# Mixture of experts in a cross-attention layer: all experts for every token, or sorted rows for seven of eight groups

## The edit

Groups 0 to 6 no longer run all experts. Their tokens form two chunks (groups 0 to 2 and 3 to 6). When the router of a chunk's last group is done, VectorE and one TensorE step (RK) count and rank the tokens of each expert; each expert gets whole tiles of 128 places. GpSimd writes each token's row twice, by indirect DMA, to its two places in DRAM (scatter, RS). Then units of two tiles are worked off, 10 for the first chunk and 12 for the second: load of the rows (TL), transpose (TX), first layer with bias (TU, one fp32 matmul of 512 columns for a tile), Gelu, transpose (TH), second layer with bias (TD), store (TS). The expert of a tile is read by TensorE into a register, and the weights are addressed by it. At the end two rows per token are gathered by indirect DMA (MG) and added with their weights (MC). Group 7 stays dense, its first layer now in fp32. The high/low split of weights and tokens is gone, and the order of all steps is a new fixed list.

The core of the diff (buffers, semaphores, bias preparation and constants are cut):

```diff
+CHUNKS = ((0, 1, 2), (3, 4, 5, 6))
+DENSE = (7,)
+CHUNK_OF = {g: c for c, groups in enumerate(CHUNKS) for g in groups}
+ROWS = [GT * len(groups) for groups in CHUNKS]
+FIRST = [GT * groups[0] for groups in CHUNKS]
+UNITS = [-(-(2 * rows + E - 1) // 2) for rows in ROWS]
...
+STEPS = """
+FW0 KK0 LR0 KV0 LN0 KK0.1 KV0.1 LX0 LR1 LS0 LE0 LS0.1 LP0 KV1 LE0.1 LN1 LP0.1 KK2 KV1.1 LX1 LR2 LT0 LS1 LT0.1
...
+CV6.1 TX0.6 CO6 RX5 CT6 RL5 RE5 CW6 SE7 RT5 TD0.4 SE7.1 CN6 RG5 SV7 RX6 SE7.2 RD5 RL6 TL0.8 RE6 RT6 RG6 SV7.1
+TX0.7 SE7.3 RD6 TU0.6 SV7.2 RK1 RS1 TH0.5 TU0.7 RS1.1 RS1.2 TL0.9 SV7.3 TS0.3 TD0.5 TX0.8 TH0.6 TS0.4 TD0.6
+TX0.9 TH0.7 TU0.8 TS0.5 TS0.6 TD0.7 TS0.7 SO7 RS1.3 TH0.8 TU0.9 RS1.4 RS1.5 RS1.6 RS1.7 ST7 TD0.8 TH0.9 SW7
+TD0.9 SN7 TL1 TX1 TL1.1 TL1.2 TX1.1 TS0.8 TU1 TS0.9 CP7 TX1.2 MG0 TL1.3 TU1.1 TL1.4 TH1 CQ7 CF7 CY7 TU1.2 TD1
+TX1.3 TL1.5 MC0 MO0 MG1 MG2 TH1.1 TU1.3 TD1.1 TX1.4 TH1.2 TU1.4 TS1 TD1.2 TL1.6 TX1.5 TH1.3 TU1.5 TS1.1 TS1.2
+TD1.3 TX1.6 TL1.7 TH1.4 CM7 TX1.7 CM7.1 TD1.4 TL1.8 CX7 MC1 TH1.5 TS1.3 TU1.6 TD1.5 TX1.8 TH1.6 TU1.7 TS1.4
+TS1.5 TD1.6 TL1.9 TX1.9 TL1.10 TH1.7 TU1.8 CZ7 CE7 MO1 TD1.7 CE7.1 TX1.10 TH1.8 CV7 TU1.9 MC2 MO2 TS1.6 TD1.8
+CV7.1 TH1.9 TL1.11 TX1.11 CO7 TS1.7 TU1.10 CT7 TD1.9 CW7 CN7 TH1.10 TS1.8 TS1.9 TU1.11 TD1.10 RX7 TH1.11 RL7 RE7
+TD1.11 RT7 RG7 MU7 MU7.1 TS1.10 TS1.11 MG3 RD7 RC7 RB7 MD7 MG4 MU7.2 MC3 MO3 MD7.1 MU7.3 MG5 MD7.2 MU7.4 MC4 MO4
+MG6 MD7.3 MU7.5 MC5 MD7.4 MU7.6 MD7.5 MO5 MU7.7 MC6 MD7.6 MD7.7 DN7 MO6 DO7
...
-        w1_high = sb("w1_high", [P, E, FF], F32R)
-        w1_low = sb("w1_low", [P, E, FF], F32R)
+        w1_sb = sb("w1_sb", [P, E, FF])
...
+        x_d = [nc.dram_tensor(f"x_d{c}", [2 * n * P, D], F32, kind="Internal").ap() for c, n in enumerate(UNITS)]
+        y_d = [nc.dram_tensor(f"y_d{c}", [2 * n * P, D], F32, kind="Internal").ap() for c, n in enumerate(UNITS)]
...
+            sp.dma_start(w1_sb[:, :, :], w1.rearrange("e d f -> d e f")).then_inc(ld_w1, 16)
+            sp.wait_ge(bias_zero, 1)
+            zeros = hid[:, :, :].rearrange("p k f -> p (k f)")
+            for c, n in enumerate(UNITS):
+                for first in range(0, 2 * n, 16):
+                    tiles = min(16, 2 * n - first)
+                    sp.dma_start(x_d[c][first * P:(first + tiles) * P].rearrange("(p k) d -> p (k d)", p=P),
+                                 zeros[:, 0:tiles * D]).then_inc(x_zero, 16)
...
+            def load_rows(c, u):
+                sp.wait_ge(scattered[c], 32 * ROWS[c])
+                last = unit_before(c, u)
+                if last:
+                    wait_small_full(sp, SMALL0["TX", *last])
+                k = unit_turn[c, u] % 2
+                sp.dma_start(x_rows[:, k], x_d[c][2 * u * P:(2 * u + 2) * P].rearrange("(k p) d -> p k d", p=P)).then_inc(
+                    rows_loaded[k], 16)
+            def store_rows(c, u):
+                wait_small_free(sp, SMALL0["TD", c, u])
+                k = unit_turn[c, u] % 2
+                sp.dma_start(y_d[c][2 * u * P:(2 * u + 2) * P].rearrange("(k p) d -> p k d", p=P), y_rows[:, k]).then_inc(
+                    y_stored[k], 16)
...
+            def scatter(c, i):
+                pool.wait_ge(sorted_ready, sort_turn["RK", c, 0] + 1)
+                pool.wait_ge(x_zero, X_ZERO)
+                for k in range(2):
+                    pool.indirect_dma_start(
+                        x_d[c], bass.IndirectOffsetOnAxis(ap=place_u[:, k, FIRST[c] + i:FIRST[c] + i + 1], axis=0),
+                        xs[:, FIRST[c] + i, :], None).then_inc(scattered[c], 16)
+            def gather(g):
+                c, n = CHUNK_OF[g], sum_turn["MC", g, 0]
+                last = unit_turn[c, UNITS[c] - 1]
+                for k in range(2):
+                    pool.wait_ge(y_stored[k], 16 * ((last - k) // 2 + 1))
+                if n > 1:
+                    pool.wait_ge(summed, n - 1)
+                for t in range(GT):
+                    for k in range(2):
+                        tile = g * GT + t
+                        pool.indirect_dma_start(
+                            picked[:, n % 2, t, k, :], None, y_d[c],
+                            bass.IndirectOffsetOnAxis(ap=place_u[:, k, tile:tile + 1], axis=0)).then_inc(
+                                gathered[n % 2], 16)
...
+                if kind == "TX":
+                    k, last = unit_turn[g, i] % 2, unit_before(g, i)
+                    if last:
+                        wait_big_full(act, BIG0["TU", *last])
+                    copy_small(n, rowsT[:, k, :], 2 * P)
+                if kind == "TU":
+                    k, last = unit_turn[g, i] % 2, unit_before(g, i)
+                    if last:
+                        wait_big_full(act, BIG0["TH", *last])
+                    wait_big_full(act, m)
+                    nc.scalar.activation(hid[:, k, :], big[m % NB][:, :], ACT.Gelu).then_inc(big_free[m % NB], 1)
+                if kind == "TH":
+                    last = unit_before(g, i, 1)
+                    if last:
+                        wait_small_full(act, SMALL0["TD", *last])
+                    wait_big_full(act, m)
+                    nc.scalar.copy(hidT[:, :], big[m % NB][:, :]).then_inc(big_free[m % NB], 1)
+                if kind == "TD":
+                    k = unit_turn[g, i] % 2
+                    if unit_turn[g, i] > 1:
+                        act.wait_ge(y_stored[k], 16 * (unit_turn[g, i] // 2))
+                    copy_small(n, y_rows[:, k].rearrange("p k d -> p (k d)"), 2 * D)
...
+                if g in DENSE:
+                    step(nc.vector.tensor_tensor(w_2, e2, w_1, ALU.mult))
+                    nc.vector.tensor_tensor(eq1, eq1, col(w_1), ALU.mult)
+                    step(nc.vector.tensor_tensor(eq2, eq2, col(w_2), ALU.mult))
+                    nc.vector.tensor_tensor(comb[:, :, :], eq1, eq2, ALU.add).then_inc(comb_ready, 1)
+                else:
+                    nc.vector.tensor_tensor(w_2, e2, w_1, ALU.mult)
+                    c = CHUNK_OF[g]
+                    nc.vector.tensor_tensor(chosen[:, g * GT + c:(g + 1) * GT + c, :], eq1, eq2, ALU.add).then_inc(chosen_ready, 1)
...
+            def sort_places(c):
+                n, rows = SMALL0["RK", c, 0], ROWS[c]
+                tiles = slice(FIRST[c], FIRST[c] + rows)
+                many = 2 * UNITS[c]
+                wait_small_full(dve, n)
+                rank = small[n % NS][:, 0:rows * E].rearrange("p (t e) -> p t e", e=E)
+                total = small[n % NS][:, rows * E:(rows + 1) * E]
+                tiles_of, base, end, begin = (need[:, k, :] for k in range(4))
+                step(nc.vector.tensor_tensor(more[:, :, 0:rows], total.unsqueeze(2).broadcast_to([P, E, rows]),
+                                             count_p[:, 0:rows].unsqueeze(1).broadcast_to([P, E, rows]), ALU.is_gt))
+                step(nc.vector.reduce_sum(tiles_of, more[:, :, 0:rows], AX.X))
+                step(nc.vector.tensor_tensor(spread[:, :, :], tiles_of.unsqueeze(1).broadcast_to([P, E, E]), lower[:, :, :],
+                                             ALU.mult))
+                step(nc.vector.reduce_sum(base, spread[:, :, :], AX.X))
+                nc.vector.tensor_tensor(end, base, tiles_of, ALU.add)
+                step(nc.vector.tensor_scalar(begin, base, float(P), None, ALU.mult))
+                nc.vector.tensor_tensor(at[:, 0:rows, :], rank, begin.unsqueeze(1).broadcast_to([P, rows, E]),
+                                        ALU.add).then_inc(small_free[n % NS], 1)
+                step(nc.vector.tensor_tensor(past[:, 0:many, :], count[0:1, 0:many].unsqueeze(2).broadcast_to([1, many, E]),
+                                             end[0:1].unsqueeze(1).broadcast_to([1, many, E]), ALU.is_ge))
+                step(nc.vector.reduce_sum(expert_f[:, 0:many], past[:, 0:many, :], AX.X))
+                nc.vector.tensor_scalar(expert_i[:, c, 0:many], expert_f[:, 0:many], E - 1.0, None, ALU.min)
+                wait_small_free(dve, n)
+                for k in range(2):
+                    step(nc.vector.tensor_tensor(mine[:, 0:rows, :], at[:, 0:rows, :], picks[:, k, tiles, :], ALU.mult))
+                    step(nc.vector.reduce_sum(place[:, k, 0:rows], mine[:, 0:rows, :], AX.X))
+                nc.vector.tensor_copy(place_u[:, :, tiles], place[:, :, 0:rows]).then_inc(sorted_ready, 1)
...
+            def weighted_sum(g):
+                n = sum_turn["MC", g, 0]
+                dve.wait_ge(gathered[n % 2], 16 * 2 * GT * (n // 2 + 1))
+                for k in range(2):
+                    for t in range(GT):
+                        ins = nc.vector.scalar_tensor_tensor(
+                            xs[:, g * GT + t, :], picked[:, n % 2, t, k, :], share[:, k, g * GT + t:g * GT + t + 1],
+                            xs[:, g * GT + t, :], ALU.mult, ALU.add)
+                    if k == 0:
+                        step(ins)
+                ins.then_inc(summed, 1)
+                dve.wait_ge(summed, n + 1)
```

(124 more changed lines are left out.)

190 lines of the change are left out of this document (146 added, 44 removed), and 4 rows, old and new, of the table START.

## What the kernel has to compute

```python
def _moe(x, rw, rb, w1, b1, w2, b2):          # E, K, D, FF = 8, 2, 128, 512
    xf = x.reshape(T, D)                      # T = 2048 tokens
    router_weights = jax.nn.softmax(xf @ rw + rb, axis=-1)
    topw, topi = jax.lax.top_k(router_weights, K)
    topw = jax.nn.softmax(topw, axis=-1)
    combine = jnp.zeros((T, E), xf.dtype).at[jnp.arange(T)[:, None], topi].add(topw)
    h = jax.nn.gelu(jnp.einsum('td,edf->etf', xf, w1) + b1[:, None, :], approximate=False)
    eo = jnp.einsum('etf,efd->etd', h, w2) + b2[:, None, :]
    return jnp.einsum('etd,te->td', eo, combine)

x = _L0_xattn_ref(x, ctx_1024, ...)                   # x + cross-attention, 16 heads of 64
x = _layernorm(x + _attn(x, x, x, ..., True), ...)    # self-attention, causal, 16 heads of 8
x = _layernorm(x + _attn(x, ctx_1024, ctx_1024, ..., False), ...)
x = _layernorm(x + _moe(x, ...), ...)
```

## Where the time went without the edit

| | |
|---|---|
| time, median of 3 runs | 562.1 us (561.23 to 564.28) |
| span of the profiled execution | 563.1 us |
| TensorE matmuls busy (PE) | 510.2 us (91%) |
| VectorE busy (DVE) | 418.7 us (74%) |
| ScalarE busy (ACT) | 278.9 us (50%) |
| GpSimd busy (POOL) | 105.8 us (19%) |
| mean granted TensorE clock | 0.976 of full speed |
| chain that ended last, by engine | PE 59%, DVE 23%, issue 7%, DMA 7% |

### Profiler output for the unedited kernel

One profiled execution on the slowest core, in us unless ns is written; L12 is line 12 of the kernel. 1 busy time (PEld: TensorE's weight loads), 2 busy tenths in 40 slices (PEclk: granted clock), 3 DMA queues, 4 the chain that ended last, 5 costly groups with the idle time before them and its releaser, 6 DMA issues.

```text
span 563.1 us, 11121 instructions
## 1 busy us (share of the span) xinstructions
PE 510.2 (91%) x4336; PEld 425.3 (76%) x4336; DVE 418.7 (74%) x1041; ACT 278.9 (50%) x526; POOL 105.8 (19%) x126
## 2 busy tenths in 40 slices
PE   1988987989897999999998999999999989999895
PEld 1845755557575768997897889789788869989895
DVE  8699989788997878867688687778868676555433
ACT  1324424323551476458538745853873664464542
POOL 5313224220502211113003001300400220000000
PEclk9989999889997999999999999999999999999798
DMA  9930410141141113300430431143042102000000
GB/s 217 283 128 0 99 16 2 30 85 37 37 112 38 39 47 70 72 3 22 104 73 4 101 67 29 33 95 73 4 116 62 21 3 69 15 1 11 1 9 10
DMA packets 65075, 31.55 MB, mean 56 GB/s; under 512 B 15864, under 2 KB 62720, under 8 KB 65024
## 3 DMA queue, kind: packets, MB, share of 16 engines
q1 hardware_dynamic: 60832, 28.75, 21.1%
q10 hardware_dynamic: 4192, 2.10, 1.6%
HBM read 19.30 MB, written 11.53 MB: 55 GB/s over the span
## 4 chain that ended last, share of the span: by engine, by line
PE 59%; DVE 23%; issue 7%; DMA 7%; SPq 3%; ACT 1%; POOL 0%; ACTq 0%; POOLq 0%
PE small L806 31%; PE big L806 23%; PE small L853 3%; DMA ks<-k_d_S 3%; SPq L298 2%; DVE pr L554 2%; DMA pr<-wk_t 2%; DVE l0m L553 2%; DVE w_low L727 1%; PE big L991 1%; DVE l0s L560 1%; DMA k_d_S<-parts_s 1%; PE big L877 1%; DVE w_high L726 1%; DVE oT_s L531 1%
## 5 line engine op out<-in xcount | busy, mean ns | idle before, releaser
L487 ACT ACTIVATE hid<-big,b_sb 128x256 f32<-128x256 f32 x256 | 100.3, 474 | 79.0 <-PE big L806 78.7
L806 PE MATMUL small<-fold_w,hid 128*128 128x128 f32 x1024 | 127.9, 279 | 0.0
L806 PEld LDWEIGHTS small<-fold_w,hid 128*128 128x128 f32 x1024 | 121.0, 194 | 4.1 <-issue 2.4
L712 DVE SCALAR_TENSOR_TENSOR xs<-small,comb,xs 128x128 f32<-128x128 f32 x128 | 39.0, 346 | 56.5 <-PE small L806 56.3
L806 PE MATMUL big<-x_high,w_high 128*128 128x256 f32 x256 | 78.0, 305 | 0.0
L806 PE MATMUL big<-x_high,w_low 128*128 128x256 f32 x256 | 72.2, 282 | 0.0
L806 PE MATMUL big<-x_low,w_high 128*128 128x256 f32 x256 | 72.2, 282 | 0.0
L605 DVE TENSOR_REDUCE negm_s<-big 128x4 f32<-128x1024 f32 (+1 forms) x48 | 56.6, 1217 | 9.8 <-PE big L806 9.5
L463 ACT ACTIVATE pt<-big 128x768 f32<-128x768 f32 x64 | 48.4, 810 | 14.6 <-PE big L806 14.5
L400 POOL TENSOR_SCALAR_AFFINE_SELECT pt<-pt 128x512 f32<-128x512 f32 x64 | 41.3, 648 | 64.7 <-ACT pt L463 62.8
L806 PEld LDWEIGHTS big<-x_high,w_high 128*128 128x128 f32 x256 | 48.7, 190 | 4.1 <-issue 3.3
(11 more groups left out here) (182 smaller groups left out, 878.4 us busy)
## 6 DMA issues: line engine op xcount, KB each, us to landing
qs<-q_d_s SPq DMA_DIRECT2D x8, 384.0 KB, 4.5
ks<-k_d_S SPq DMA_DIRECT2D x16, 192.0 KB, 5.1
qc<-q_d_c SPq DMA_DIRECT2D x8, 384.0 KB, 4.0
hid<-w SPq DMA_DIRECT2D x2, 1024.0 KB, 9.0
q_d_s<-parts_s SPq DMA_DIRECT2D x8, 192.0 KB, 2.1
k_d_S<-parts_s SPq DMA_DIRECT2D x8, 192.0 KB, 2.2
q_d_c<-parts_c SPq DMA_DIRECT2D x8, 192.0 KB, 2.1
q_d_s<-parts_s SPq DMA_DIRECT2D x8, 128.0 KB, 2.1
```

Of the source, the lines that this page charges most:

```text
L487: ins = nc.scalar.activation(hid[:, i % 2, c, :], big[m % NB][:, c * S:(c + 1) * S], ACT.Gelu, bias=b1_sb[:, i * FC + c:i * FC + c + 1])
L712: ins = nc.vector.scalar_tensor_tensor(xs[:, g * GT + t, :], small[n % NS][:, t * D:(t + 1) * D], comb[:, g * GT + t, e:e + 1], xs[:, g * ...
L806: return nc.tensor.matmul(out_, lhsT, rhs, start=start, stop=stop)
```

## A guess before measuring

VectorE was to set the pace up to group 6's router, some 380 us; late units (87), group 7's attention (25), dense group (28) and last norm and store (8) made 528, register loads (20) 548 us, range 508 to 596 us.

## Measured

New time over old: 1.0604, so slower.

| | before | after |
|---|---|---|
| time, median of 4 runs | 562.75 us (561.23 to 564.28) | 597.92 us (593.67 to 599.33) |
| ratio after / before | | 1.0604, 95% interval 1.0545 to 1.0663 |
| span of the profiled execution | 563.1 us | 597.6 us |
| TensorE busy | 510.2 us | 480.6 us |
| mean granted TensorE clock | 0.976 | 0.912 |

What follows compares the result with a forecast made beforehand.

Steps and rivals of the forecast that it cites:

- 140 us of TensorE work by the prediction's count: Sorted experts and dense group: 22 units at 5.1 us take 112 us, the dense group of group 7 takes 28 us.
- up to group 6's router VectorE sets the pace: Start to group 6's router: about 325 of VectorE's 418.7 us, at 88% busy and with the start, some 380 us.
- The 88%: VectorE's busy share assumed up to group 6's router, taken from the early window of before, ahead of the experts.
- TensorE's work falls by 64 us (510 to 446 us): Whole kernel: 22 sorted units replace 56 dense group-and-expert steps; TensorE falls from 510 to about 446 us, not gained in full.
- 97.74% busy in the middle of before: Middle of the kernel before: TensorE taken as the bound, 97.74 of 100 us busy against VectorE's 77.04.
- 148 us of work plus 20 us for loads: Behind group 6's router: 17 units 87 us, group 7's attention 25, dense group 28, last norm and store 8, loads 20.
- 5.1 + 1.2 = 6.3 us: One sorted unit: 5.1 us of transposes and both layers with bias, plus four register loads at 0.3 us exposed each.
- Register loads, 0.3 us each on 68 of them, 20 us: The 17 units behind group 6's router: four expert-number loads each on TensorE, 0.3 us exposed per load, 20 us.
- The way to slower that the prediction named: Late units: every register load stops TensorE for an uncovered microsecond, 68 us, giving 596 us; slower overall had 0.35.

## Review

### Why the prediction was wrong

The prediction was 548 us, range 508 to 596 us, with 0.57 for faster; the kernel took 597.9 us.

**The main cause.** The dense experts that the change removes had cost little. With all of them left out the kernel before takes 486.0 us instead of 563.4 us: 204 us of TensorE work for 77 us. They lay where TensorE would have waited for the attention, the largest share of it for keys that are stored to DRAM and loaded again (7.0 us of such waits before, 47.3 us with the experts left out), and they kept TensorE's clock up (0.976 against 0.834). The sorted experts and the dense group that stays are 140 us of TensorE work by the prediction's count, but cost 91 us (597.9 against 506.7 us with them left out). So 64 us less work bought nothing. Five early units (of the 22 units of two tiles of 128 rows) stand between attention steps and cost nothing that can be measured (598.4 us without them); five behind group 6's router cost 10 us (588.6 us without them), and 17 of the 22 and the dense group stand behind it.

The loss of 35 us divides at one mark, group 7's cross-attention norm. It comes at 511.5 us before and at 549.2 us after, 38 us later, and the rest is 3 us shorter. Without any experts it comes at 467.3 us in the old order and at 480.2 us in the new one. So 13 us of the 38 are the new order of the attention, which brings group 6 forward and leaves group 7 to run alone behind it, and 25 us are experts: the dense ones had added 44 us ahead of the mark, the sorted ones add 69 us. The two kernels without experts were run once each, and no run tried another place for group 7.

**The failed step: up to group 6's router VectorE sets the pace, with 325 us of work at 88% busy, so that the second chunk (groups 3 to 6) can be sorted at 380 us.** Its ranking starts at 447.4 us, 67 us later. VectorE's work was counted well (320.2 us measured), its share wasn't: 72% of the stretch. The 88% had been taken from a window of before in which TensorE was equally busy. In the kernel before without its experts VectorE is busy for 74% of the 444.3 us up to group 6's norm (327.9 us); 325 us at that share would have given some 440 us. With the reloads of keys and queries left out for groups 1 to 7, the kernel took 553.3 us, and VectorE did the same work by 399.4 us. So the round trips through DRAM, and not VectorE, held the attention back for 48 of the 67 us, a part of which can be the clock; what holds the other 19 us stays open. Taking TensorE work out of the stretch gained nothing that can be measured (598.4 us with five early units left out).

**TensorE's work falls by 64 us (510 to 446 us): right.** At full-speed clock it fell by about 60 us. That TensorE was 97.74% busy in the middle of before was read as a sign that it is the bound there. It wasn't shown by that: here the busy TensorE held a queue of independent work, and with this work out 127 of its 204 us turned into waits and slower matmuls.

**Behind the router: 148 us of work plus 20 us for loads. Measured 150.2 us.** The sum came out 18 us too high, which hid a part of the 67 us: 548 + 67 - 18 = 597 us. A unit with its four loads had been put at 5.1 + 1.2 = 6.3 us and took 5.69 us in a dense stretch, some 10 us for 17 units; the other 8 us weren't taken apart. TensorE is busy for 131.2 us of that stretch, and yet its work isn't all that counts there: with five late units left out (28 us by that price) the kernel gained 10 us.

**Register loads, 0.3 us each on 68 of them, 20 us: right in kind, somewhat high.** With the expert of each tile fixed at build time, and so without loads, the kernel took 582.3 us, 16 us less (give or take 6 us): 0.24 us for each of the 68 late loads, 0.18 us for each of all 88. In a dense stretch a unit became 0.50 us shorter, 0.12 us a load. The way to slower that the prediction named, a microsecond for each load, didn't happen; that the kernel came out within 2 us of the 596 us of that way is chance. The Trainium skill ("DMA: Bandwidth & Descriptors", section "Latency and other measured facts") gives about 0.6 us as the floor of a `tensor_load`; an estimate by that page is 53 us for 88 loads, three times what the run shows, and the measurement decides.

**The clock was not in the sum.** The granted clock fell from 0.976 to 0.912 on average, as waits opened between groups of matmuls. Filling the reload waits with idle matmuls brought it to 0.960, and the kernel took 590.2 us, 8 us less (give or take 5 us), whatever the idle matmuls themselves cost included. The Trainium skill ("TensorE: Matmul & The Clock Gate", section "HAM oscillation — how this bites in real kernels") describes such an engine that falls back to the lower clock in each DMA wait, and counts half the time at the lower level as lost; the trace agrees with the first in so far as the clock rose from 0.912 to 0.960 when the reload waits were filled. By the second, an estimate is 29 us for the 58 us less at the lower level, and the run gained 8 us.

### What to carry to other kernels

A busy engine is worth relieving only where its work stands on the chain that sets the time; leave that work out once and time what remains before pricing its removal (here 204 us of work were worth 77 us). If independent work fills another stage's waits, cutting it exposes the waits, and work that can start only after a late point (a sort over several groups) can't fill the earlier ones. To predict the pace of a stage from an engine's busy share, take the share from a run in which nothing else fills the window (here VectorE's 74% and not 88%). And a version with a part left out shows more when the same mark is read in each: that told 13 us that the new order costs from 8 us that the leaving out itself had made.

### What the runs showed of the hardware

- Register loads on TensorE from SBUF, with matmuls addressed by them, cost 0.18 us each over the kernel (16 us for 88, give or take 6 us), measured by taking them out, and 0.12 us each between two units in a dense stretch (5.69 against 5.19 us for four).
- An indirect DMA of 128 rows of 512 bytes occupies GpSimd for 0.96 to 0.98 us (28 scatters 27.4 us, 28 gathers 26.9 us), without showing among TensorE's larger waits.
- At 76% busy with waits between its groups, TensorE ran at a mean clock of 0.83 in a stretch of 100 us; at 97.7% busy before, at 1.00.
